# Linear attention: the inverse normaliser spread over the heads as three stacked BF16 parts in one pass

### What does this kernel compute?

```python
q = split_heads(x @ Wq)
k = split_heads(x @ Wk)
v = split_heads(x @ Wv)
q = jax.nn.elu(q) + 1.0
k = jax.nn.elu(k) + 1.0
k_sum = k.sum(axis=2)
z = jnp.einsum('bhnd,bhd->bhn', q, k_sum)[..., None] + EPS
kv = jnp.einsum('bhnd,bhne->bhde', k, v)
out = jnp.einsum('bhnd,bhde->bhne', q, kv) / z
out = out.transpose(0, 2, 1, 3).reshape(x.shape[0], x.shape[1], H * DH)
return out @ Wo + bo
```

### What does the change do?

The inverse normaliser is split into three BF16 parts (high, middle, low) that are stacked at partitions 0, 32 and 64 of a BF16 `wide` of 96 rows: GpSimd copies the high part, ScalarE the middle, VectorE the low. `select` is BF16 and has three stacked sets of rows, so one BF16 multiplication per step sums the parts. The spread's lag is 13 steps instead of 12, the projection's 15 instead of 13. The second half of the mixes goes to a PSUM bank of its own (`proj[:, 3]`), and the first half-result of each batch is kept at step 24 instead of 21.

```diff
+    SPREAD_LAG, PROJECT_LAG = 13, 15
...
-        pick = ph.sb("pick", [P, 16])
-        select = ph.sb("select", [P, 16, DH])
+        pick = ph.sb("pick", [96, 16])
+        select = ph.sb("select", [96, 16, DH], BF16)
...
-        wide = ph.sb("wide", [P, 2, BANK])
+        wide = ph.sb("wide", [96, 2, BANK], BF16)
...
-                if 2 * b + part > 0:
-                    pe.wait_ge(mix_done, 2 * b + part)
+                    if b > 0:
+                        pe.wait_ge(mix_done, 2 * b - 1)
+                else:
+                    pe.wait_ge(val_done, 2 * TPB * (b + 1))
...
-                        last = nc.tensor.matmul(small[rows, 0, c % 4 * P:(c % 4 + 1) * P], kvT[rows, c * DH:(c + 1) * DH],
+                        last = nc.tensor.matmul((small[:, 0, :], proj[:, 3, :])[part][rows, c % 4 * P:(c % 4 + 1) * P], kvT[rows, c * DH:(c + 1) * DH],
...
             def spread(b, u):
                 half, c = u // 8, u % 8
                 if c == 0:
-                    pe.wait_ge(wide_done, 4 * (2 * b + half + 1))
+                    for r in range(3):
+                        pe.wait_ge(stacked[r], 4 * (2 * b + half + 1))
...
                 elif u == 1:
-                    pe.wait_ge(val_done, 2 * TPB * (b + 1))
+                    pe.wait_ge(mix_done, 2 * b + 2)
...
+            def stack_middle(b, half):
+                act.wait_ge(split_done, 4 * (2 * b + half) + 2)
+                for j in range(4):
+                    nc.scalar.activation(wide[32:48, half, j * P:(j + 1) * P], rest[32 * j:32 * j + 16, half, :],
+                                         ACT.Copy).then_inc(stacked[1], 1)
...
                 for u in range(STEPS):
                     query_parts(b, u)
+                    if u == 11:
+                        stack_middle(b, 0)
...
+                stack_middle(b, 1)
...
+                if g in (TPB - 1, 2 * TPB - 1):
+                    for half in range(2):
+                        i = 2 * (g // TPB) + half
+                        pool.wait_ge(norm_done, i + 1)
+                        for j in range(4):
+                            nc.gpsimd.tensor_copy(wide[0:16, half, j * P:(j + 1) * P],
+                                                  norm[32 * j:32 * j + 16, half, :]).then_inc(stacked[0], 1)
+                            pool.wait_ge(stacked[0], 4 * i + j + 1)
...
                 dve.wait_ge(norm_done, 2 * b + half + 1)
+                at = 4 * (2 * b + half)
+                nc.vector.tensor_copy(high[:, half, :], norm[:, half, :]).then_inc(split_done, 1)
+                dve.wait_ge(split_done, at + 1)
+                nc.vector.tensor_tensor(rest[:, half, :], norm[:, half, :], high[:, half, :],
+                                        ALU.subtract).then_inc(split_done, 1)
+                dve.wait_ge(split_done, at + 2)
+                nc.vector.tensor_copy(middle[:, half, :], rest[:, half, :]).then_inc(split_done, 1)
+                dve.wait_ge(split_done, at + 3)
+                nc.vector.tensor_tensor(low[:, half, :], rest[:, half, :], middle[:, half, :],
+                                        ALU.subtract).then_inc(split_done, 1)
+                dve.wait_ge(split_done, at + 4)
                 for j in range(4):
-                    rows = slice(32 * j, 32 * j + 16)
-                    nc.vector.tensor_copy(wide[rows, half, j * P:(j + 1) * P], norm[rows, half, :]).then_inc(wide_done, 1)
+                    nc.vector.tensor_copy(wide[64:80, half, j * P:(j + 1) * P],
+                                          low[32 * j:32 * j + 16, half, :]).then_inc(stacked[2], 1)
...
                         nc.vector.tensor_copy(mix[:, 4 * (u - 2):4 * (u - 1), :].rearrange("p c n -> p (c n)"),
-                                              small[:, 0, :]).then_inc(mix_done, 1)
+                                              (small[:, 0, :], proj[:, 3, :])[u - 2]).then_inc(mix_done, 1)
...
-                    if u == 21:
+                    if u == 24:
                         keep_y(b, 0)
```

More of the change, by code:

```diff
@@ L435, in linear_attention_phase @@
         norm = ph.sb("norm", [P, 2, P])
-        wide = ph.sb("wide", [P, 2, BANK])
+        high = ph.sb("high", [P, 2, P], BF16)
+        middle = ph.sb("middle", [P, 2, P], BF16)
+        rest = ph.sb("rest", [P, 2, P])
+        low = ph.sb("low", [P, 2, P])
+        wide = ph.sb("wide", [96, 2, BANK], BF16)
         qz = ph.sb("qz", [P, 3, BANK])
@@ L443, in linear_attention_phase @@
         (k_psum, v_psum, exp_done, relu_done, key_done, val_done, tile_used, kvT_done, total_done, ksum_psum,
-         ksum_done, mix_psum, mix_done, q_psum, q_exp, q_relu, q_done, z_psum, z_kept, norm_done, wide_done, spread_done,
+         ksum_done, mix_psum, mix_done, q_psum, q_exp, q_relu, q_done, z_psum, z_kept, norm_done, spread_done,
          qz_done, qz_used, y_kept, bias_psum, bias_done, cleared, pick_done, select_done) = (
@@ L447, in linear_attention_phase @@
                                 "kvT_done", "total_done", "ksum_psum", "ksum_done", "mix_psum", "mix_done", "q_psum",
-                                "q_exp", "q_relu", "q_done", "z_psum", "z_kept", "norm_done", "wide_done", "spread_done",
+                                "q_exp", "q_relu", "q_done", "z_psum", "z_kept", "norm_done", "spread_done",
                                 "qz_done", "qz_used", "y_kept", "bias_psum", "bias_done", "cleared", "pick_done",
                                 "select_done"))
+        split_done = ph.sem("split_done")
+        stacked = [ph.sem(f"{x}_stacked") for x in ("high", "middle", "low")]
         nz = Normaliser(nc, m, ph, "n_", True, True, EARLY[s])
@@ L579, in _ @@
                         accumulate(g - 1)
-                for u in range(STEPS + 13):
+                for u in range(STEPS + PROJECT_LAG):
                     if u < STEPS:
@@ L590, in _ @@
                         normaliser(b, u - 3)
-                    if 12 <= u < STEPS + 12:
-                        spread(b, u - 12)
+                    if SPREAD_LAG <= u < STEPS + SPREAD_LAG:
+                        spread(b, u - SPREAD_LAG)
                     if b + 1 < BATCH and u == STEPS + 3:
                         project_kv(STEPS * (b + 1))
-                    if u >= 13:
-                        project_out(b, u - 13)
+                    if u >= PROJECT_LAG:
+                        project_out(b, u - PROJECT_LAG)
                 if b + 1 < BATCH:
@@ L635, in _ @@
             nc.gpsimd.memset(wide[:], 0.0).then_inc(cleared, 1)
[L636 to L641, removed]
+            for r in range(1, 3):
+                first = m.ident[0:96, 0:16] if r == 1 else pick[:]
+                pool.wait_ge(pick_done, r - 1)
+                nc.gpsimd.tensor_tensor(pick[:], first, m.ident[0:96, 32 * r:32 * r + 16], ALU.add).then_inc(pick_done, 1)
+            pool.wait_ge(pick_done, 2)
+            nc.gpsimd.tensor_copy(select[:], pick[:].unsqueeze(2).broadcast_to([96, 16, DH])).then_inc(select_done, 1)
             for g in range(BATCH * TPB):
@@ L708, in _ @@
                     nz.batch_step(dve, n - 17)
-                for u in range(STEPS + 12):
+                for u in range(STEPS + SPREAD_LAG):
                     if u < STEPS:
@@ L724, in _ @@
                         nc.vector.tensor_copy(mix[:, 4 * (u - 2):4 * (u - 1), :].rearrange("p c n -> p (c n)"),
-                                              small[:, 0, :]).then_inc(mix_done, 1)
+                                              (small[:, 0, :], proj[:, 3, :])[u - 2]).then_inc(mix_done, 1)
                     if u in (10, STEPS + 2):
                         invert(b, (u - 10) // 8)
-                    if u >= 12:
-                        divide(b, u - 12)
+                    if u >= SPREAD_LAG:
+                        divide(b, u - SPREAD_LAG)
                     if b == 1:
                         nz.batch_step(dve, 15 + u)
-                    if u == 21:
+                    if u == 24:
                         keep_y(b, 0)
```

### What does the profiler show before the change?

The page is one execution under the profiler, slowest core; times in us unless marked ns, Lnnn a source line. Parts: engine busy times, 40 slices in busy tenths (PEclk is TensorE's granted clock), DMA queues, the critical chain, the costliest instruction groups (busy, mean ns, idle before and its releaser), DMA issues. The chain is left out here.

```text
span 3068.7 us, 55194 instructions
## 1 busy us (share of the span) xinstructions
PE 2687.8 (88%) x21248; PEld 1681.8 (55%) x21268; DVE 2044.1 (67%) x4287; ACT 1582.1 (52%) x3097; POOL 1094.2 (36%) x800
## 2 busy tenths in 40 slices
PE   8985899989799799999999799788877898877898
PEld 4552455566676566666666466465643344333565
DVE  5668999945644555546664666365547999997654
ACT  4334788862523444444554556265547667643422
POOL 3201000001143344434443445054326778764400
PEclk9995899989899899999999899998999999999899
DMA  1000000001130200000000000000013434431000
GB/s 56 1 4 1 2 3 3 3 2 62 46 95 22 86 1 1 1 1 1 1 1 1 29 1 1 1 1 1 1 45 117 144 132 145 145 135 64 1 1 14
DMA packets 34228, 105.41 MB, mean 34 GB/s; under 512 B 3456, under 2 KB 14592, under 8 KB 33200
## 3 DMA queue, kind: packets, MB, share of 16 engines
q1 hardware_dynamic: 31952, 97.69, 9.3%
q0 software_dynamic: 2016, 4.19, 0.4%
HBM read 94.01 MB, written 7.86 MB: 33 GB/s over the span
## 5 line engine op out<-in xcount | busy, mean ns | idle before, releaser
L2121 POOL TENSOR_TENSOR many_probs<-many_probs,many_rinv 128x2048 f32<-128x2048 f32 (+7 forms) x128 | 269.6, 2106 | 358.5 <-DVE many_rinv L2161 358.5
L1101 DVE TENSOR_REDUCE heads_halfmax<-heads_qmajor 128x1 f32<-128x512 f32 x512 | 316.5, 683 | 32.7 <-PE heads_qmajor L962 29.3
L3509 DVE TENSOR_TENSOR_SCAN stream_state<-stream_decay,stream_state 128x512 f32<-128x512 f32 x256 | 306.9, 1237 | 0.8 <-ACT stream_decay L3341 0.5
L1066 ACT ACTIVATE weights<-heads_kmajor 128x1024 f32<-128x1024 f32 x256 | 259.3, 1026 | 71.8 <-PE heads_kmajor L974 66.4
L2090 ACT ACTIVATE many_probs<-many_score,many_negmax 128x1024 f32<-128x1024 f32 (+7 forms) x256 | 187.4, 737 | 173.2 <-DVE many_negmax L2145 173.2
L2145 DVE TENSOR_REDUCE many_negmax<-many_score 128x1 f32<-128x1024 f32 (+7 forms) x256 | 184.5, 752 | 106.0 <-PE many_score L2019 104.3
L3179 PE MATMUL stream_yacc<-stream_state,ident 128*128 128x512 f32 x512 | 249.1, 614 | 0.4 <-POOL stream_state L3471 0.4
L3341 ACT ACTIVATE stream_decay<-weights,mamba_negA 128x512 f32<-128x512 f32 x256 | 173.0, 689 | 112.5 <-DVE stream_state L3509 111.3
L3471 POOL TENSOR_TENSOR stream_state<-XN,stream_state 128x1024 f32<-128x1024 f32 x85 | 200.2, 2359 | 81.6 <-DVE stream_state L3509 81.3
L2027 PE MATMUL many_ring<-ident,many_probs 128*128 128x128 f32 x1152 | 174.6, 279 | 23.4 <-POOL many_probs L2121 6.5
L3500 DVE TENSOR_TENSOR stream_state<-stream_bspread,stream_du 128x1024 f32<-128x1024 f32 x128 | 153.8, 1202 | 46.6 <-POOL stream_du L3447 38.6
(11 more groups left out here) (590 smaller groups left out, 6009.0 us busy)
## 6 DMA issues: line engine op xcount, KB each, us to landing
XN<-mamba_crows SPq DMA_DIRECT2D x85, 512.0 KB, 3.7
stream_crow<-mamba_crows SPq DMA_DIRECT2D x43, 512.0 KB, 3.7
weights<-in_w_dram SPq DMA_DIRECT2D x1, 6148.0 KB, 17.8
weights<-in_w_dram SPq DMA_DIRECT2D x1, 4274.0 KB, 12.9
weights<-in_w_dram SPq DMA_DIRECT2D x1, 3296.0 KB, 10.8
swiglu_pairs<-swiglu_fetched SPq DMA_DIRECT2D x1, 2310.0 KB, 10.5
weights<-in_w_dram SPq DMA_DIRECT2D x1, 2112.0 KB, 8.1
swiglu_fetched<-swiglu_pairs SPq DMA_DIRECT2D x4, 528.0 KB, 7.3
```

The costliest lines, as they stand in the source:

```text
L1066: nc.scalar.activation(probs_of(k).rearrange("p (a n) -> p a n", a=2), kmajor[:, at:at + 2, :], ACT.Exp, scale=SC).then_inc(exp_done, 1)
L1101: nc.vector.tensor_reduce(halfmax[:, g % 2, at, h % 2:h % 2 + 1], qmajor[:, (2 * n + j) % 3, :], AX, ALU.max).then_inc(max_done, 1)
L2121: nc.gpsimd.tensor_tensor(pair, pair, rinv[:, n % 4, :].unsqueeze(2).broadcast_to([P, 2, wide]), ALU.mult).then_inc(norm_done, 1)
L3509: nc.vector.tensor_tensor_scan(h[:, part(half)], decay[:, (2 * g + half) % DECAYS, :], h[:, part(half)], 0.0 if half == 0 else h[:, BANK - ...
```

### How long did it take before?

| what | before |
|---|---|
| median of 3 runs | 3070.49 us (3070.28 to 3073.95) |
| the profiled execution | 3070.49 us, span 3068.7 us |
| TensorE busy, whole span | 2687.8 us (88%) |
| VectorE busy, whole span | 2044.1 us (67%) |
| first and last spread matmul | start at 79.7 and 206.1 us |

### What was expected?

The prediction took TensorE to bound the kernel where the change acts. Its terms, -25.5 us for the spread, -0.5 for the mixes' second bank and +3 for waits, gave -23 us: 3047.5 us, between 3043.5 and 3054.

### Faster or slower?

The kernel now needs 0.68% less time.

| | before | after |
|---|---|---|
| median | 3070.68 us | 3051.69 us |
| ratio, 95% interval | | 0.9932 (0.992 to 0.9945) |
| profiled execution, span | 3070.49 us, 3068.7 us | 3053.97 us, 3052.2 us |
| last output projection of the stage ends | 208.61 us | 192.59 us |
| first matmul of the next stage starts | 223.59 us | 207.98 us |

The change takes 19.0 us off; 23 us had been forecast, and the range held the time. In the profiled executions the stage ends 16.0 us earlier (206.51 + 2.10 = 208.61 us against 189.75 + 2.84 = 192.59 us).

A forecast was written before the change was run, and what follows sets the result against it.

The forecast's parts named there:

- the one BF16 pass: Spread on TensorE: one BF16 pass takes a quarter of the FP32 spread's 1.07 us, 0.27 us, saving 24 to 25.7 us.
- The time given back: Waits in the linear attention behind the longer inversion, 3 us in the sum, against 0.5 us gained by the mixes' second bank.
- the waits behind a longer inversion: Second half of each batch: divisions queue behind the longer VectorE inversion, so some 2 to 3 us come back.
- the mixes' second bank: Second PSUM bank for the mixes: up to 1 us more gain, entered in the sum as 0.5 us.
- the 1.9 us of wait for the first half's inverse: First half: one more step of lag about covers the longer inversion, so the spread's 1.9 us wait stays much the same.
- One reason for the waits: Second half of batch 1: divisions also queue behind the normaliser's merges, part of the 2 to 3 us coming back.
- The copies beside it: Copies on ScalarE and GpSimd run beside the inversion; if GpSimd's take 1 us each, 3 us more are lost.

### Why was the prediction right in direction and range, and 4 us too low?

- **The main cause of the gain is the one BF16 pass, as predicted.** The prediction put the whole gain on TensorE, which bounds the linear attention. With the spread put back to FP32 and all else as changed, the kernel took 3075.32 us beside 3072.64 us for the kernel before; with BF16 types alone in the kernel before it took 3055.19 us. The changed kernel took 3051.69 us. So the type of the spread carries the gain of 19 us: a spread that held TensorE for 0.86 to 0.96 us holds it for 0.22 us. With FP32 spreads the lags and the bank bring nothing. Behind a short spread they do count: with one BF16 part the attention took 132.22 us at the old lags, and 127.25 us with the longer lags, the second bank and GpSimd's copies, one half-clock stretch in each profile.
- **The failed step is the size of that term.** The prediction divided the group's busy time, 34.2 us, by 32 spreads, took 1.07 us for a spread and a quarter of it for BF16, and so 24 to 25.7 us for the change. From start to start an FP32 spread holds TensorE for 0.86 us, or 0.96 us where it stands behind a normaliser step (seven in each batch, as 96.05 - 95.09 us), and a BF16 spread at full clock for 0.22 us, but for the first of each batch (0.38 us). That is about 18 x 0.64 + 14 x 0.74 = 21.9 us, 3.6 us less than the 25.5 us that went into the sum. The quarter itself was right: 4 x 0.22 = 0.88 us. "FP8 and Floating Point Precision" of the Trainium skill, in "TensorE Precision Notes", says of true FP32 that it makes four passes through the array; the trace agrees with 0.86 against 0.22 us. "Perfetto Trace Analysis" of the Trainium skill, in "Identifying the Most-Contended Engine", calls TensorE's busy share no good measure of how close a kernel is to the roofline, because pipelined instructions look smaller in the trace. Here the busy time misled in the other direction: it was the larger one, 1.07 us for 0.86 us from start to start.
- **The time given back was sized about right.** The prediction had 3 us for the waits behind a longer inversion, less 0.5 us for the mixes' second bank: 2.5 us. The waits grew by 2.8 us (2.3 us of it for the divisions), the wait for the mixes, 0.9 us, went, and so TensorE's waits in the attention grew from 3.1 to 5.0 us, by 1.9 us. Without half clocks the attention became 19.5 us shorter (149.22 to 129.76 us from the first key sums to the last output projection). Counted one by one from start to next start, less waits, the 32 spreads went from 29.1 to 7.4 us there, 21.7 us less, and the query projections took 0.3 us more: 21.7 - 1.9 - 0.3 = 19.5 us. That the 1.9 us of wait for the first half's inverse would stay (2.0 us) was also right.
- **One reason for the waits was wrong.** The prediction let batch 1 wait longer than batch 0 because the normaliser's merges delay the divisions. The merges stand before the inversion and behind the next division, outside the wait, and the inversion starts within 0.1 us of its input in both batches. Batch 0 waits 0.5 us and batch 1 2.1 us because batch 0 has 1.7 us of the next batch's projections in the gap. The wait itself comes from VectorE's order: a division queued behind an inversion that takes 3.6 us instead of 2.3.
- **The copies beside it were cheap.** The prediction feared 1 us for each of GpSimd's copies; they take 0.29 us, ScalarE's 0.31 us. Only ScalarE's do not run quite beside the rest: query features queue behind its four copies, and TensorE waits 0.2 us for them in each batch.
- **The clock added scatter that the prediction did not foresee.** In the first profile of the changed kernel two stretches of about 4 us ran at granted clocks of 0.54 and 0.57, near the lower level of 1.2 GHz instead of 2.4, and cost 3.2 us; in the second profile they ran at 1.00.
- **What stays open:** with the split left out (high part alone) the attention is 2.5 us shorter than in the changed kernel's undisturbed profile, although one half-clock stretch fell into it, but the medians beside each other, 3048.61 and 3051.18 us, do not resolve that, since the seven later stages alone took 2837.3 to 2844.8 us with the same instructions. No run takes the lags, the second bank and GpSimd's copies apart behind a BF16 spread, and none has the split in three at the old lags, so what each is worth there is not shown. Why the clock fell in one profile of the changed kernel and not in the other is open too.

### What carries over to other kernels?

Price a TensorE operation by the time from its start to the next start in the timeline, not by its group's busy time: records overlap, and a saving taken from them came out 3.6 us too large in 25. When an operation on the bounding engine is made four times faster, the short chains that its length used to cover come to light, so look up which engine's queue feeds it: here one division behind a 3.6 us inversion. Where a gain of a few microseconds sits in one stage of a kernel of 3 ms, compare that stage's own length in the traces, since the other stages can scatter by more than that: here by 7.5 us.

### What did the runs show of the hardware?

The granted clock fell to about half for some 4 us early in batch 1, behind the 16 one-column multiplications of the key sums and with TensorE busy throughout, in six of the seven profiles of the changed and the altered kernels and not in the seventh: in the changed kernel itself, with the same instructions, it was 0.54 in one profile and 1.00 in the other. Behind one and the same wait of 2.11 us it was 0.57 in one profile and 1.00 in the other. So a single profile with such a stretch, or without, shows neither that a change brings it nor that it takes it away.
